# Differential attention on one core: tiles of the values and of A 160 bytes lower, another order of the values' matmuls

**Trace summary.** The page is one execution under the profiler, slowest core; times in us unless marked ns, Lnnn a source line. Parts: engine busy times, 40 slices in busy tenths (PEclk is TensorE's granted clock), DMA queues, the critical chain, the costliest instruction groups (busy, mean ns, idle before and its releaser), DMA issues.

```text
span 241.4 us, 5538 instructions
## 1 busy us (share of the span) xinstructions
PE 235.9 (98%) x2003; PEld 233.8 (97%) x2003; DVE 166.1 (69%) x418; ACT 153.3 (64%) x400; POOL 120.7 (50%) x101
## 2 busy tenths in 40 slices
PE   7999999999999999999999999999999999999994
PEld 6999999999999999999999999999999999999993
DVE  2377767766666777667667776676677666667782
ACT  4646566667766666776666667766656677666763
POOL 2484066545456664544566545446665544562240
DMA  6910434456345545555453545543545445433204
GB/s 218 354 45 0 130 100 165 138 170 172 99 157 155 169 157 165 157 174 160 123 156 121 164 163 166 174 152 114 155 151 160 157 164 175 131 134 125 94 0 176
DMA packets 32714, 35.26 MB, mean 146 GB/s; under 512 B 4016, under 2 KB 19632, under 8 KB 32688
## 3 DMA queue, kind: packets, MB, share of 16 engines
q1 hardware_dynamic: 32256, 34.75, 45.7%
q10 hardware_dynamic: 432, 0.17, 0.3%
HBM read 18.65 MB, written 16.25 MB: 145 GB/s over the span
## 4 chain that ended last, share of the span: by engine, by line
ACT 48%; DVE 26%; PE 10%; issue 7%; DMA 6%; SPq 1%; POOL 1%; DVEq 0%
ACT a_cut L560 13%; DVE x_l L640 10%; ACT e_nat L550 8%; ACT x_h L530 8%; ACT t_h L536 8%; DVE neg_max L666 7%; ACT a_h L545 6%; ACT v_h L541 5%; PE o_ps L289 3%; DMA a_dram<-a_blocks 3%; DVE neg_top L673 3%; DVE exp_bias L675 3%; DMA a_keys<-a_dram 2%; DVE r_den L679 2%; PE t_ps L289 1%
## 5 line engine op out<-in xcount | busy, mean ns | idle before, releaser
L252 POOL TENSOR_TENSOR a_l<-a_keys,a_h 128x512 fp32r<-128x512 f32 x30 | 38.8, 1294 | 93.7 <-ACT a_h L545 93.7
L550 ACT ACTIVATE e_nat<-s_ps,exp_bias 128x256 f32<-128x256 f32 x64 | 29.8, 470 | 64.7 <-DVE exp_bias L675 64.7
L262 POOL TENSOR_TENSOR x_h<-x_col,zeros 128x512 fp32r<-128x512 f32 x31 | 40.1, 1294 | 11.8 <-DMA x_col<-in_x_columns 7.5
L661 DVE STREAM_TRANSPOSE a_blocks<-a_cut 128x512 f32<-128x512 f32 x30 | 21.3, 711 | 33.8 <-ACT a_cut L560 33.7
L264 POOL TENSOR_TENSOR x_l<-x_col,x_h 128x512 fp32r<-128x512 f32 x31 | 40.4, 1302 | 2.4
L560 ACT ACTIVATE a_cut<-e_nat,neg_alpha_p,r_den 128x256 f32<-128x256 f32 x60 | 32.8, 595 | 6.9 <-DVE r_den L679 6.9
L640 DVE SCALAR_TENSOR_TENSOR x_l<-o_ps,rT,x_h 128x256 fp32r<-128x256 f32 x64 | 28.0, 479 | 7.5 <-ACT x_h L530 7.5
L647 DVE SCALAR_TENSOR_TENSOR t_l<-t_ps,h0T,t_h 128x256 fp32r<-128x256 f32 x64 | 28.0, 480 | 1.5 <-ACT t_h L536 1.1
L530 ACT ACTIVATE x_h<-o_ps,rT 128x256 fp32r<-128x256 f32 x64 | 27.1, 481 | 1.9 <-PE o_ps L289 1.4
L536 ACT ACTIVATE t_h<-t_ps,h0T 128x256 fp32r<-128x256 f32 x64 | 26.1, 458 | 1.4 <-PE t_ps L289 1.4
L289 PE MATMUL v_ps<-wv_h,x_h 128*128 128x258 f32 x128 | 26.0, 285 | 0.0
(11 more groups left out here) (113 smaller groups left out, 517.3 us busy)
## 6 DMA issues: line engine op xcount, KB each, us to landing
x_col<-in_x_columns SPq DMA_DIRECT2D x32, 256.0 KB, 3.3
out<-o_sb SPq DMA_DIRECT2D x31, 256.0 KB, 3.4
a_dram<-a_blocks SPq DMA_DIRECT2D x30, 256.0 KB, 2.3
a_keys<-a_dram SPq DMA_DIRECT2D x120, 64.0 KB, 2.0
wv_in<-in_wv_rows SPq DMA_DIRECT2D x2, 256.0 KB, 5.8
wk2T_in<-in_wk_columns SPq DMA_DIRECT2D x1, 257.0 KB, 5.0
we_in<-in_we_rows SPq DMA_DIRECT2D x1, 256.0 KB, 3.2
wp_in<-in_wp_rows SPq DMA_DIRECT2D x1, 256.0 KB, 4.4
```

The costliest lines, as they stand in the source:

```text
L252: nc.gpsimd.tensor_tensor(a_l[:, i % 2].rearrange("p k (s b j) -> p (k s) b j", s=ST, b=QB), keys_of(i), a_h[:, i % 2].bitcast(F32).rearra ...
L262: nc.gpsimd.tensor_tensor(x_h[:, j % 2], x_col[:, j % NX], zeros[:], ALU.add).then_inc(xh_done, 1)
L550: last = activation(e_nat[:, s, :], s_ps[:, s, :], ACT.Exp, bias=exp_bias[:, s:s + 1], accum_out=den[:, s:s + 1])
```

**Timings so far.**

| What | Value |
|---|---|
| median of the runs | 242.6 us |
| the profiled execution's own time | 243.25 us |
| span of its profile | 241.4 us |
| TensorE matmul busy | 235.9 us (98%), 2003 matmuls |
| VectorE busy | 166.1 us (69%) |
| ScalarE busy | 153.3 us (64%) |
| GpSimd busy | 120.7 us (50%) |
| chain that ended last, shares | ScalarE 48%, VectorE 26%, TensorE 10%, issue 7%, DMA 6% |
| granted clock of TensorE | 1.00 |

**Computes.**

```python
u = gelu(cond @ W_proj + b_proj)
x = x + (u @ W_u)[:, None, :] + x @ W_e                  # x1
Q2, K2 = x @ Wq2 + bq2, x @ Wk2 + bk2
V  = concat([cond broadcast, x]) @ Wv + bv
A1 = Q1 @ K1.T / 16        # Q1, K1 from cond alone, the same for every row
A  = softmax(Q2 @ K2.T / 16) - alpha * softmax(A1)
out = x + A @ V
```

**Patch.** The gap of 40 floats between `t_l` and `v_h` is taken out, so that all that is declared behind it (`v_h`, `v_l`, the tiles of the softmax and of A, `o_sb`, `xw_last`) lies 160 bytes lower in each partition. The values' twelve matmuls are the same as before, in another order: for each block of rows the four that stream Wv2's high part, then for both blocks the two that stream its low part.

```diff
         t_l = sb("t_l", [P, 2, DT, S], F32R)
-        gap_behind_t = sb("gap_behind_t", [P, 40])
         v_h = sb("v_h", [P, NV, ST, D], F32R)
...
             def values(i):
                 n = i % 2
-                for k in range(ST):
-                    c0 = slice(k * P, (k + 1) * P)
-                    split_product(v_ps[:, k, 0:VN], [(x1_h[:, n, c, c0], wv_h[:, c, 0:VN]) for c in range(DT)])
-                    split_product(v_ps[:, k, 0:D], [(x1_h[:, n, c, c0], wv_l[:, c, :]) for c in range(DT)], start=False)
-                    last = split_product(v_ps[:, k, 0:VN], [(x1_l[:, n, c, c0], wv_h[:, c, 0:VN]) for c in range(DT)], start=False)
+                queries_of = [slice(k * P, (k + 1) * P) for k in range(ST)]
+                for k, c0 in enumerate(queries_of):
+                    split_product(v_ps[:, k, 0:VN], [(x1_h[:, n, c, c0], wv_h[:, c, 0:VN]) for c in range(DT)]
+                                  + [(x1_l[:, n, c, c0], wv_h[:, c, 0:VN]) for c in range(DT)])
+                for k, c0 in enumerate(queries_of):
+                    last = split_product(v_ps[:, k, 0:D], [(x1_h[:, n, c, c0], wv_l[:, c, :]) for c in range(DT)], start=False)
                 last.then_inc(v_done, 1)
```

**Forecast.** The prediction took the 6.91 us loop on ScalarE and VectorE as the bound, so TensorE's 0.14 us a round (4.2 us in 30) would not count; only some tenths at start and end took 242.6 to 242.2 us, range 240.2 to 243.3.

**After the run.** The kernel now needs 0.58% more time.

The changed kernel took 246.45 us, the median of 43 runs (242.35 to 252.54), against 243.51 us for the kernel before (42 runs). The ratio is 1.0058 (95% interval 1.0037 to 1.0080): slower by little, but clear of noise. That ratio leaves out runs that are over 1.5% above the fastest of their kernel, 27 of the 43 and 5 of the 42 (249.5 to 251.5 us, a time that no profile explains); the medians of all runs stand at 246.45 / 243.51 = 1.012. The profiled execution of the change took 245.7 us, its span is 243.8 us (before: 241.4 us).

The account below looks back on a forecast made before the run.

Parts of the forecast that it names:

- ScalarE and VectorE set the round: Steady-state rounds: the chain from one v_h to the next runs through ScalarE and VectorE alone, 6.91 us, no matmul a link.
- TensorE waited for A's low part: Mix's last four matmuls: whatever TensorE gains, it will wait again for A's low part, which GpSimd subtracts in 1.29 us.
- faster by 0.14 us a round: TensorE's matmuls: possible gain of 0.14 us a round, 4.2 us in 30 rounds, only if TensorE set the pace.
- The values' order: Values' matmuls: two take 0.24 us, at the others' pitch 0.225; a gain of 0.09 us over six pairs.
- The seam from mix to queries: TensorE's step from mix to queries: may give back 0.04 and 0.01 us.
- The strongest way to slower: Moved tiles cost ScalarE or VectorE 0.1 us a round, or A's keys land after a_h starts: 245.6 us.
- A coming back later from its transposition: At a_h: the moved tiles bring A's keys in later than a_h starts, with 30 x 0.1 us to 245.6 us.
- The loop of 6.91 us: Waits on ScalarE and VectorE from v_h through the softmax steps to v_h again; holds no operation the change shortens.
- within 2% of the time of before: Whole kernel: chance 0.94 of staying within 2%, 0.03 of faster and 0.03 of slower by over 2%.

**Why the prediction was wrong.**

The main cause: in this stream of weight loads and matmuls TensorE runs at one of two paces, 113.3 or 117.5 ns a matmul, and the change took out both places that had brought it back to the short one. A round, the 60 matmuls of one batch element, takes the changed kernel 6.91 us at the short pace and 7.10 us at the long one; the profiled execution fell into the long pace at 95 us and stayed there for 18 whole rounds, 18 x 0.19 = 3.4 us. With the tiles moved alone the ratio to the kernel before was 1.0004, with the new order of the values' matmuls alone 0.9998, with both 1.0058. With both, but the old order in every fourth batch element, it was 1.0019, no measurable difference to the kernel before, and the long pace lasted a round and a half.

In the traces from 30 us on, all eight stretches at the long pace that came to the values in the old order ended there (seven with the tiles moved alone, one with the old order in every fourth element), and all five that came to the values in the new order passed them. The other place is a seam, where the matmuls of one kind follow those of another: from the scores to the mix of A with the values. With the tiles where they were before, one stretch came to it and ended there; with the tiles moved, the long pace passed that seam round after round.

Point by point:

- That ScalarE and VectorE set the round, at 6.91 us, was right for the kernel before. With the tiles moved alone TensorE's own round without a wait fell from 6.89 to 6.87 us and the time did not follow: TensorE waited for A's low part (made by GpSimd, read by the last matmuls of the mix) instead, as forecast.
- The change was to make TensorE faster by 0.14 us a round, a gain that is not collected. This term failed, in size and in sign. The values' order was to give 0.09 us of it: at the short pace the values take 1.44 us after the change, 1.43 before, and the first four matmuls of x1's rows behind them 0.48 us in place of 0.45. The seam from mix to queries did shrink, to 0.46 us for four. Together the round without a wait grew from 6.89 to 6.91 us, and at the long pace it is 7.10 us.
- The strongest way to slower was to be a cost on ScalarE or VectorE, or A coming back later from its transposition. This is the step that failed. The pace of 0.45 us for four matmuls was taken as a property of each kind, so that a smoother seam could only gain; TensorE as the source of a slow-down was not weighed. In the profile of the changed kernel 93% of the chain that ended last is TensorE, and in the long stretch A's low part is ready 0.88 us ahead. The loop of 6.91 us hides a gain of TensorE, but not a loss past 6.91 us: 7.10 us a round makes TensorE the bound.
- The time was to be 242.2 us, between 240.2 and 243.3. 43 runs of the change have their median at 246.45 us, above the range. That it would stay within 2% of the time of before, given a chance of 0.94, came out, but not for the reason given. The fastest run, 242.35 us, is near the forecast; that it hardly fell into the long pace is inferred from the rounds of 6.91 us, for that run has no profile.

The waits for A's low part, which the prediction saw as harmless, are where the long pace begins: in both profiled executions of the change, with the tiles moved alone, with the new order alone and with the old order in every fourth element the stretches shown begin at the four matmuls that read it. Not every such wait does it. In the first profile of the change the four take 0.56 us and the long pace follows, in the second they take 0.55 us and it does not, and later 0.47 us and it does. In the kernel before, the seam from mix to queries behind them looked like a cost (0.49 us for four); behind 37 us the twelve matmuls of the queries take 1.38 us at most there, so the long pace does not get through them. That this seam ends it is not shown: with the new order alone one stretch passed the same seam.

What stays open is why a load and a matmul keep a pace, and which waits start the long one. The Trainium skill (TensorE: Matmul & The Clock Gate, Back-to-back issue gap) says that the spacing in a stream of such pairs is set by both together. The trace agrees so far as the columns alone do not set it: with the same 256 columns and a granted clock of 1.00 the spacing is 113.3 or 117.5 ns. Which distance between tiles ends the long pace was not tried.

**What to carry to other kernels.**

Read the start-to-start time of one unchanged kind of matmul at several times of a trace before taking it for that kind's cost: if it has two values, ask what switches it. A seam that looks like waste can be what returns the engine to its better pace, so take out such seams one at a time, and judge by many runs, since the time then depends on whether and when a wait sets the pace. And an engine that only follows another's loop has nothing to gain from being faster, but may have hardly any room to be slower: here TensorE needed 6.89 us of its own against a loop of 6.91 us.

**What was not expected of the hardware.**

One stream of 128x128 weight loads and 256-column matmuls ran at 113.3 or 117.5 ns a matmul at one granted clock, 1.00, with modelled durations of 276 and 281 ns. The long pace was kept over 18 rounds of 60 matmuls, through kinds with different tiles. A wait of some 0.1 us (0.56 us for four matmuls) started it once, and another about as long (0.55 us) did not. One pass of the values' twelve matmuls in the old order ended it, eight times of eight; the seam from scores to mix, with tiles that lie 160 bytes higher than in the change, ended it in the one stretch that came to it.
